# Summing four weighed expert rows per token: one half on TensorE in PSUM, instead of on GpSimd

## The diff under test

GpSimd adds nothing in the tail any more. PE puts the own rows of all eight tiles into a PSUM bank each (a product with the identity matrix, f32), and then, for each tile, two more products with the identity add ACT's two weighed rows in the same bank. ACT weighs two choices in every tile. DVE adds the other two choices, the first onto the bank, the second onto that. ACT takes the root of a pair of tiles two tiles later than before, and the finishes move by as much; the parts of the polish steps are laid between DVE's additions from tile 3 on. The last tile is finished by DVE instead of ACT, with a semaphore of its own for its store.

```diff
@@ -195,9 +195,8 @@
         h16 = [w[:, parts_from + DC * NEXP:EW * WE].rearrange("p (c n) -> p c n", c=DC) for w in (w_hi, w_lo)]
 
         yg = w_hi[:, 0:2 * T * K * D].bitcast(F32).rearrange("p (j d) -> p j d", d=D)
-        weighted = part_of(front, 0, [4, 3, D])
-        two_sum = part_of(front, 12 * D, [T, D])
-        acc = part_of(front, 20 * D, [T, D])
+        weighted = part_of(front, 0, [4, 2, D])
+        acc = part_of(front, 8 * D, [T, D])
 
         ident = cst[:, C_ID:C_ID + P]
         before16 = sc16[:, P:2 * P]
@@ -272,7 +271,7 @@
         shares_ready = sem("shares_ready")
         weighted_ready = sem("weighted_ready")
         two_ready = sem("two_ready")
-        first_sum = sem("first_sum")
+        last_ready = sem("last_ready")
         gath = [sem(f"gath{n}") for n in range(AHEAD)]
         xt_done = sem("xt_done")
         xth_ready = sem("xth_ready")
@@ -384,13 +383,6 @@
 
 
 
-        def on_act(t):
-
-            return 3 - t % 2
-
-        def weighted_by(t):
-            return sum(on_act(n) for n in range(t + 1))
-
         SPLITS_AT_QK, SPLITS_AT_VALUES = (2, 1), 3
 
         LAG_PT, LAG_AV, LAG_PJ, LAG_FIN, LAG_XT, LAG_LG = 1, 2, 3, 4, 5, 6
@@ -432,7 +424,10 @@
             for t in range(T):
                 sp.dma_start(yg[:, t * K:(t + 1) * K, :], y_rows[t]).then_inc(yg_in[t], 16)
             for t in range(T):
-                sp.wait_ge(fin_ready, t + 1)
+                if t < T - 1:
+                    sp.wait_ge(fin_ready, t + 1)
+                else:
+                    sp.wait_ge(last_ready, 1)
                 sp.dma_start(out_rows[:, t, :], acc[:, t, :]).then_inc(out_stored[t % 2], 16)
             for n in range(2):
                 sp.wait_ge(out_stored[n], 16 * T // 2)
@@ -485,17 +480,6 @@
                 pool.indirect_dma_start(
                     y_dram.ap(), bass.IndirectOffsetOnAxis(ap=home[:, j:j + 1], axis=0),
                     ring_twos[j // 2 % 4][:, j % 2, :], None).then_inc(homed[j % AHEAD], 16)
-
-            for t in range(T):
-                s = two_sum[:, t, :]
-                pool.wait_ge(weighted_ready, weighted_by(t) - on_act(t) + 2)
-                ins = pool.tensor_tensor(s, weighted[:, t % 4, 0, :], weighted[:, t % 4, 1, :], ALU.add)
-                if on_act(t) == 3:
-                    ins.then_inc(first_sum, 1)
-                    pool.wait_ge(first_sum, t // 2 + 1)
-                    pool.wait_ge(weighted_ready, weighted_by(t))
-                    ins = pool.tensor_tensor(s, s, weighted[:, t % 4, 2, :], ALU.add)
-                ins.then_inc(two_ready, 1)
 
         @block.tensor
         def _(pe):
@@ -794,6 +778,22 @@
                     shared_down_mm(s - 1)
                 if SHARED <= s - 2 < UNITS:
                     down_mm(s - 2, experts_of[s - 2 - SHARED])
+
+
+
+            pe.wait_ge(clipped, UNITS)
+            pe.wait_ge(ht_ready, PAIRS)
+            pe.wait_ge(y_put, 2 * PAIRS)
+            pe.wait_ge(y_even, TWOS // 2)
+            pe.wait_ge(y_odd, TWOS // 2)
+            pe.wait_ge(shared_ready, SHARED)
+            for t in range(T):
+                pe.matmul(bank[t][:, 0:D], ident, x1[:, t, :], start=True, stop=False)
+            for t in range(T):
+                pe.wait_ge(weighted_ready, 2 * t + 2)
+                for k in range(2):
+                    mm = pe.matmul(bank[t][:, 0:D], ident, weighted[:, t % 4, k, :], start=False, stop=(k == 1))
+                mm.then_inc(two_ready, 1)
 
         @block.vector
         def _(dve):
@@ -1203,22 +1203,17 @@
                 done[0] += 1
                 return done[0]
 
-            def others(t):
+            def add_part(t, k, before):
 
                 a = acc[:, t, :]
-                dve.wait_ge(yg_in[t], 16)
-                for k in range(on_act(t), K):
-                    added = mark(dve.scalar_tensor_tensor(
-                        out=a, in0=yg[:, t * K + k, :], scalar=pk[:, t, k:k + 1],
-                        in1=x1[:, t, :] if k == on_act(t) else a, op0=ALU.mult, op1=ALU.add))
-                    if k < K - 1:
-                        dve.wait_ge(tail, added)
-                return added
-
-            def all_four(t, before):
-                dve.wait_ge(tail, before)
-                dve.wait_ge(two_ready, t + 1)
-                return mark(dve.tensor_tensor(acc[:, t, :], acc[:, t, :], two_sum[:, t, :], ALU.add))
+                if before is None:
+                    dve.wait_ge(yg_in[t], 16)
+                    dve.wait_ge(two_ready, t + 1)
+                else:
+                    dve.wait_ge(tail, before)
+                return mark(dve.scalar_tensor_tensor(
+                    out=a, in0=yg[:, t * K + k, :], scalar=pk[:, t, k:k + 1],
+                    in1=bank[t][:, 0:D] if before is None else a, op0=ALU.mult, op1=ALU.add))
 
             def polish_part(g, i, before):
 
@@ -1237,21 +1232,24 @@
 
             dve.wait_ge(shares_ready, 1)
             polished = None
-            added = others(0)
             for t in range(T):
-                summed = all_four(t, added)
-                if t + 1 < T:
-                    added = others(t + 1)
-                dve.wait_ge(tail, summed)
-                measured = mark(dve.bn_stats(bst[:, t, :], acc[:, t, :]))
-                if t >= 2:
-                    polished = polish_part(t // 2 - 1, t % 2 * 2, polished)
-                dve.wait_ge(tail, measured)
+                g, part = (t - 3) // 2, (t - 3) % 2 * 2
+                added = add_part(t, 2, None)
+                if t >= 3:
+                    polished = polish_part(g, part, polished)
+                added = add_part(t, 3, added)
+                if t >= 3:
+                    polished = polish_part(g, part + 1, polished)
+                dve.wait_ge(tail, added)
+                dve.wait_ge(tail, mark(dve.bn_stats(bst[:, t, :], acc[:, t, :])))
                 dve.bn_aggr(mv[:, t, :], bst[:, t, :]).then_inc(var3_ready, 1)
-                if t >= 2:
-                    polished = polish_part(t // 2 - 1, t % 2 * 2 + 1, polished)
+            for i in range(2, 4):
+                polished = polish_part(T // 2 - 2, i, polished)
             for i in range(4):
                 polished = polish_part(T // 2 - 1, i, polished)
+            dve.wait_ge(norm_ready, T // 2)
+            dve.tensor_scalar(acc[:, T - 1, :], acc[:, T - 1, :], rs[:, T - 1:T], nt[:, T - 1, 0:1],
+                              ALU.mult, ALU.add).then_inc(last_ready, 1)
 
         @block.scalar
         def _(act):
@@ -1487,9 +1485,13 @@
                 act.wait_ge(yg_in[t], 16)
                 if t >= 4:
                     act.wait_ge(two_ready, t - 3)
-                for k in range(on_act(t)):
+                for k in range(2):
                     act.activation(weighted[:, t % 4, k, :], yg[:, t * K + k, :], ACT.Copy,
                                    scale=pk[:, t, k:k + 1]).then_inc(weighted_ready, 1)
+
+            def root_of(g):
+                act.wait_ge(var3_ready, 2 * g + 2)
+                rstd(slice(2 * g, 2 * g + 2), rstd3_ready)
 
             def finish(t):
 
@@ -1500,15 +1502,16 @@
             act.wait_ge(shares_ready, 1)
             for t in range(T):
                 weigh(t)
-                if t >= 2 and t % 2 == 0:
-                    act.wait_ge(var3_ready, t)
-                    rstd(slice(t - 2, t), rstd3_ready)
                 if t >= 4 and t % 2 == 0:
-                    for n in (t - 4, t - 3):
-                        finish(n)
-            act.wait_ge(var3_ready, T)
-            rstd(slice(T - 2, T), rstd3_ready)
-            for n in range(T - 4, T):
+                    root_of(t // 2 - 2)
+                if t >= 6 and t % 2 == 0:
+                    finish(t - 6)
+                    finish(t - 5)
+            root_of(T // 2 - 2)
+            for n in range(T - 6, T - 4):
+                finish(n)
+            root_of(T // 2 - 1)
+            for n in range(T - 4, T - 1):
                 finish(n)
```

## The program it belongs to

```python
topv = topv / (topv.sum(axis=-1, keepdims=True) + 1e-20)      # 4 weights per token
acc  = sum over the 4 choices of topv[k] * expert_k(flat)      # body of the scan
out  = acc + _clamped_swiglu(flat, shared_gate_w, shared_up_w, shared_down_w)
x    = _layernorm(x + out, axis=-1)                            # mean, variance, (x - mean) / sqrt(var + eps)
```

## The kernel as it stood

| | |
|---|---|
| time, median of 3 | 265.38 us (265.19 to 265.46) |
| profiled execution | 266.42 us, span 264.5 us |
| busy in the whole span | PE 188.0, DVE 189.5, ACT 139.0, POOL 79.6 us |
| gathers of the choices, eight of 512 KB | issued from 234.71 us, first one in use at 238.7 us |
| busy, 238.0 to 264.5 us | DVE 16.95, ACT 13.86, POOL 8.83, PE 0 us |
| granted clock of PE, 230 to 264.5 us | 0.50 |
| granted clock of PE, 121 to 124 us and 133 to 136 us | 0.50 and 1.00 |

### One profiled run, no edit

One profiled execution on the slowest core, in us unless ns is written; L12 is line 12 of the kernel. 1 busy time (PEld: TensorE's weight loads), 2 busy tenths in 40 slices (PEclk: granted clock), 3 DMA queues, 4 the chain that ended last, 5 costly groups with the idle time before them and its releaser, 6 DMA issues.

```text
span 264.5 us, 5115 instructions
## 1 busy us (share of the span) xinstructions
PE 188.0 (71%) x1464; PEld 147.3 (56%) x1464; DVE 189.5 (72%) x505; ACT 139.0 (53%) x337; POOL 79.6 (30%) x90
## 2 busy tenths in 40 slices
PE   0499990999998469755889989989989997100000
PEld 0235440478897357643778989869968995000000
DVE  2986777748879888986399789968876773105972
ACT  2688856727577623042136657654564566305563
POOL 0000005000001000017777773000745775725331
PEclk9999998569999957975699999999999999755555
DMA  7947654625555810003334330000221222349512
GB/s 189 340 188 205 187 156 153 189 65 144 179 156 159 292 68 0 0 4 99 99 103 112 105 105 20 4 4 2 79 83 68 94 93 72 113 137 354 189 59 99
DMA packets 17016, 31.54 MB, mean 119 GB/s; under 512 B 2528, under 2 KB 10080, under 8 KB 16992
## 3 DMA queue, kind: packets, MB, share of 16 engines
q1 hardware_dynamic: 13920, 22.84, 27.9%
q0 software_dynamic: 3072, 8.39, 10.0%
HBM read 24.93 MB, written 6.29 MB: 118 GB/s over the span
## 4 chain that ended last, share of the span: by engine, by line
PE 46%; DVE 24%; DMA 10%; ACT 8%; issue 7%; POOL 3%; SPq 1%; ACTq 0%; POOLq 0%; DVEq 0%
PE bank L519 22%; DMA front<-in_experts 6%; DVE w_lo L823 5%; PE bank L589 4%; PE bank L575 3%; PE bank L640 3%; PE bank L630 3%; PE bank L554 2%; PE bank L665 2%; PE bank L685 2%; DMA middle<-in_expand 2%; ACT w_hi L1281 2%; DMA w_hi<-choice_rows 1%; DVE rings L1113 1%; POOL choice_rows L485 1%
## 5 line engine op out<-in xcount | busy, mean ns | idle before, releaser
L823 DVE SCALAR_TENSOR_TENSOR w_lo<-front,w_hi 128x768 f16<-128x768 f32 x32 | 32.5, 1026 | 8.0 <-ACT w_hi L1281 8.0
L1281 ACT ACTIVATE w_hi<-front 128x768 f16<-128x768 f32 x32 | 26.8, 837 | 9.4 <-DMA front<-in_experts 9.2
L1113 DVE TENSOR_SCALAR rings<-bank 128x512 f32<-128x512 f32 x36 | 24.7, 688 | 9.3 <-PE bank L519 9.0
L1439 ACT ACTIVATE rings<-bank 128x256 f16<-128x256 f32 x32 | 12.3, 384 | 29.8 <-PE bank L685 29.7
L1444 ACT ACTIVATE middle<-bank 128x256 f32 x64 | 24.4, 381 | 4.5 <-ACT middle L1444 4.5
L519 PE MATMUL bank<-rings,w_hi 128*128 128x128 f16 x256 | 25.9, 219 | 0.4 <-ACT middle L1444 0.3
L485 POOL DMA_INDIRECT choice_rows<-logit_work,home x16 | 15.7, 983 | 34.1 <-DVE logit_work L1141 30.1
L519 PE MATMUL bank<-w_hi,oh 128*128 x128 | 23.7, 273 | 2.9 <-DVE rings L1113 2.0
L519 PE MATMUL bank<-rings,w_lo 128*128 128x128 f16 x128 | 23.7, 219 | 0.0
L519 PE MATMUL bank<-w_hi,logit_work 128*128 x128 | 23.6, 273 | 0.1
L460 POOL DMA_INDIRECT logit_work<-x_rows,token x16 | 16.0, 999 | 24.7 <-DVE token L1073 20.1
(11 more groups left out here) (188 smaller groups left out, 491.1 us busy)
## 6 DMA issues: line engine op xcount, KB each, us to landing
front<-in_experts SPq DMA_DIRECT2D x32, 384.0 KB, 3.5
w_hi<-choice_rows SPq DMA_DIRECT2D x8, 512.0 KB, 7.4
front<-in_x SPq DMA_DIRECT2D x2, 512.0 KB, 4.9
x_rows<-z_sb SPq DMA_DIRECT2D x8, 128.0 KB, 3.0
out<-front SPq DMA_DIRECT2D x8, 128.0 KB, 1.7
cst<-in_consts SPq DMA_DIRECT2D x1, 740.5 KB, 8.4
middle<-in_expand SPq DMA_DIRECT2D x1, 576.0 KB, 5.5
middle<-in_expand SPq DMA_DIRECT2D x1, 512.0 KB, 7.0
```

The costliest lines, as they stand in the source:

```text
L823: dve.scalar_tensor_tensor(out=w_lo[:, cols], in0=w_in[:, e % RING, :], scalar=UP, in1=w_hi[:, cols], op0=ALU.mult, op1=ALU.subtract).then ...
L1113: dve.tensor_scalar(gu[:, u % 2, :], source[:, :], most, -most, ALU.min, ALU.max).then_inc(clipped, 1)
L1281: act.activation(w_hi[:, e * WE:(e + 1) * WE], w_in[:, e % RING, :], ACT.Copy, scale=UP).then_inc(whi_ready, 1)
L1439: act.activation(hTs[:, u % 3, 0, :], bank[HT[u % 2]][:, 0:2 * P], ACT.Copy).then_inc(hth_ready, 1)
```

## Measured

Faster: a run takes 1.6% less time than it did.

The changed kernel takes 260.99 us (median of 4, 260.16 to 261.93) against 265.28 us for the kernel before (264.87 to 265.46): ratio 0.984, 95% interval 0.980 to 0.988, so it is faster by 1.6%, clear of the noise. The profiled execution took 260.16 us, its span is 258.3 us.

What follows compares the result with a forecast made beforehand. A ring of waits bounded the tail before; afterwards PE and DVE pace alike. PE ends at 254.1 us, DVE 255.9, finishes 258.1, span 260.3 against 264.5: 4.2 off 265.38 gives 261.2 us, range 259.5 to 263.0.

Steps and rivals of the forecast that it cites:

- the sum: Tail from first weighed rows at 239.7 us through PE, DVE, root, finishes and last store: 260.3 us of span against 264.5.
- DVE's tile: DVE in the tail: two additions 0.51 us apart, 0.4 measuring, 0.3 aggregating, two small polish steps, about 1.8 us a tile.
- PE's pace: PE in the tail: two products per tile on the path, overlapping over tiles, about 1.75 us each at clock 0.50.
- the last store: End of the tail: the last store takes 2.2 us as before, after ACT's finishes at 258.1 us.
- a ring: Tail after 238.7 us: no engine full, waits set the pace, about 5.5 us a pair of tiles, 25.8 us the stage.
- the later roots: ACT's tail: moving the roots later takes away ACT's wait, 8.9 us before.
- 608 ns: DVE's own additions in the tail before: this average, against 0.41 us while GpSimd is quiet.
- the one with the rising clock: PE in the tail: if its granted clock rises there, the time is 260 us.
- the last finishes: End of the tail: ACT's last three finishes take 1.6 us, half a microsecond each, ending at 258.1 us.
- The way to end slower: Tail: ACT's root wait holds back weighing, no overlap, 3.1 us a tile, about 269 us; slower given 0.04.

## Looking back

### Why the prediction was right

It forecast 261.2 us, and the kernel measured 260.99 us (265.28 before). Measured a second time it took 259.98 us, against 265.32 us for the kernel before. The mechanism was right; three sizes in the sum were off: DVE's tile, PE's pace and the last store. The steps, one by one:

**The main cause: ACT's roots.** The prediction named a ring (ACT weighs, an adder adds, DVE adds and measures, ACT's next root waits for DVE) and said that the later roots take ACT's wait away. That is what happened. ACT's roots waited 8.9 us in the tail before and 1.4 us after, and the tail shrank from 25.8 to 20.8 us. The chip showed that this is the part without which nothing is gained: TensorE's additions with the roots in their old place took 266.43 us against 265.32 us before (ratio 1.005, interval 1.002 to 1.008), with a tail of 28.4 us in a traced execution 1.5 us above that median, while the old GpSimd sums with only the roots, finishes and polish steps moved two tiles later took 261.98 us, with a tail of 23.8 us. The prediction took both parts into one sum and did not separate them; moved alone, the additions to PE are a loss.

**GpSimd's absence is the second part, and counts only once the order is right.** With late roots, PE in place of GpSimd gains a further 2.0 us in the medians (261.98 to 259.98 us). In the traces the tail is 3.1 us shorter (23.8 to 20.7 us), but the one traced execution lies 0.5 us above its median and the other 0.7 us below. The prediction's reading that DVE's additions are stretched by GpSimd was right. Its 608 ns are the mean of the eight that join GpSimd's sum, of which three took 0.86 to 0.97 us and five 0.41 to 0.43 us. With twelve GpSimd additions that nobody reads put beside the changed kernel, the tail grew by 1.5 us: about 1.1 us because two of DVE's eight additions of two large SBUF operands took 1.00 and 0.91 us instead of 0.48 us and two polish steps were stretched too, and 0.4 us because DVE waited for the last tile's products, which ran at the lower clock. The Trainium skill (SBUF — State Buffer, "Who interferes with whom") says that a DVE instruction with two SBUF inputs contends with a GpSimd instruction that reads SBUF, and one with at most one SBUF input, outside the two-port modes, does not. The trace agrees: the same addition with a PSUM bank in place of the second large SBUF input took 468 ns without and 470 ns with GpSimd's additions beside it. Another part is less work: before, DVE made 12 weighed and 8 plain additions a tail, about 12 x 0.48 + 8 x 0.41 = 9.0 us unstretched, now 16 weighed ones of 0.48 us, 7.7 us.

**The last tile on DVE brought next to nothing.** It was not tried alone, but the traces show it: from ACT's last root to the end of the span 4.6 us passed before (259.91 to 264.5 us) and after (253.70 to 258.3 us). DVE ended the last tile at 255.36 us, before ACT ended tile 6 at 255.61 us, but SP issues the stores in order, tile 6 at 255.63 us and the last one at 256.02 us. So from ACT's last finish to the end it took 2.7 us, where the sum had the 2.2 us of before.

**The size of DVE's tile was too large.** The sum took 1.8 us for each tile: two additions 0.51 us apart, 0.4 us to measure, 0.3 us to aggregate, which leaves about 0.1 us for two polish steps. Measured were 1.57 to 1.58 us from one tile to the next. The term that was off is the aggregation: its instruction takes 0.18 us, but the next tile's addition starts 0.10 us after it. The polish steps take 0.15 us each, but DVE runs them while an addition waits for the one before it, so that two additions with their two polish steps took 1.05 us in all (247.28 to 248.33 us), and the measuring 0.42 us.

**PE's pace was too slow.** The sum had PE at a granted clock of 0.50 throughout, 1.75 us a tile, and alike with DVE in setting the pace. In the trace the clock stood at 0.50 from 238.5 to 242.5 us and at 1.00 from 244.5 us, after PE had been busy without a gap from 238.5 us. A tile's two products took 2.09 us at first, as forecast, and 1.13 us at the end. In the first three tiles PE and DVE did pace alike (DVE took them up at 240.73, 242.39 and 244.10 us, and PE needed 1.71 us a tile). From the fourth tile on, DVE alone set the pace, at 1.57 us. The gathers are a limit close below it, for ACT's weighing waited for the gathers, whose tiles come 1.5 us apart (weighings at 238.98, 240.49, 242.00 and 243.50 us). So of the two ways that the prediction named, the one with the rising clock came true, for which it gave 260 us; its 261.2 us rested on the other.

**That the time came within 0.2 us is in part luck.** The forecast put the end 260.3 - 238.7 = 21.6 us behind the first weighing; in the trace it came 20.8 us behind it. From DVE's first tile to its last 11.3 us passed (240.73 to 252.01 us), where the sum had PE's 7 x 1.75 = 12.3 us. The last tile, the root and the last finishes were shorter by 0.1 us or a little more each, and the last store 0.5 us longer. The forecast took 4.2 us off. The medians fell by 4.3 us when first measured and by 5.3 us the second time, and the tail in the traces by 5.0 us.

**The way to end slower was real, but for another kernel.** The prediction gave about 269 us for the case that ACT's root holds back the weighing and nothing overlaps. With the roots left in their old place this happened in part: the last two pairs of tiles took 6.2 us each from root to root, 3.1 us a tile as that case had it, the first pair only 4.9 us, and the time was 266.43 us. With the roots two tiles later it did not happen; the longest wait of a root was 1.1 us, and that was the last root, which has to wait for the last tile.

What stays open is how the 2.0 us (3.1 us in the traces) that PE's additions bring beyond the order divide between contention and DVE's smaller work. With GpSimd adding and the roots late, DVE's twenty large additions took 12.4 us in all, seven of them stretched, against 9.0 us unstretched; the changed kernel's sixteen took 7.6 us. That is 3.4 us of stretching and 1.4 us of work less, more than the whole, and no run took the one away from that kernel without the other. The 1.1 us measured with GpSimd's additions put back is a lower figure, because only eight of the changed kernel's large additions still read two large SBUF operands.

### What to carry to other kernels

When engines pass tiles round a ring, look at what an in-order engine does just before the work that feeds the others: a small instruction that waits there (here a 0.2 us root that waited 2.0 to 2.6 us) can cost its wait on every lap, and moving it a tile or two later can be worth more than moving the heavy work to another engine. Test the order and the new engine apart, since the order alone gave 3.3 us here and the new engine alone lost 1.1 us. TensorE is also priced at its slow clock where it idles between tiles (2.08 us for two products instead of 1.13 us here), so look whether the ring keeps it fed before such work is put there. And look at what runs in order behind the last work: finishing the last tile on another engine gained nothing here, because its store was issued behind that of the tile before.

### What the runs showed of the hardware

- TensorE's granted clock depended on the order of another engine's program. With late roots PE was busy without a gap for 8.6 us from the first tile on, its granted clock rose from 0.50 to 1.00 within that time, and it was still 1.00 after the 1.69 us in which PE stood idle before the last tile. With early roots PE stood idle for 3.23 us and then 2.38 us before its last three tiles, the mean clock of the tail was 0.56, and the last tile's two f32 products of 128x256 took 2.08 us instead of 1.13 us. With late roots and GpSimd busy beside it, PE stood idle for 2.63 us before the last tile, and its products took 2.08 us at 0.50 too.
- An addition on DVE of 128x256 f32 costs 468 ns on average with its second large operand in a PSUM bank and 485 ns with it in SBUF, and only the second kind is stretched by GpSimd, to as much as 1.00 us. The small polish steps (128x2, all operands in SBUF) were stretched as well, 0.31 us for one that takes 0.15 us beside an idle GpSimd.
- Where the two engines met, one of them took longer, and it was not always DVE. At 243.71 us both started together, and DVE's addition took 1.00 us and GpSimd's 0.73 us. At 242.13 us DVE's started first and took 0.48 us; GpSimd's, started at 242.20 us, took 0.99 us instead of 0.72 us.
